# Cross-attention of a decoder layer: from bf16 parts stacked through HBM to fp32 in 32-row strips kept in SBUF

## Chip, core and metric

One core of a Trainium2 chip runs the whole layer as one program. The metric is the device time of one execution in microseconds.

## What is computed

A decoder layer on x of shape (2, 1024, 256), with 16 heads of 16: gated causal self-attention, then cross-attention on a context of 77 tokens, then a mixture of experts. Each has a residual and a layer norm behind it. The change is in the middle one:

```python
x = layernorm(x + self_attention(x))
qm = heads(x @ Wq.T + bq); km = heads(ctx @ Wk.T + bk); vm = heads(ctx @ Wv.T + bv)
scores = where(mask, qm @ km.T / sqrt(16), -1e8)      # (2, 16, 1024, 77)
x = layernorm(x + softmax(scores) @ vm @ Wo.T + bo)
x = layernorm(x + shared_expert(x) + routed_experts(x))
```

## The kernel before

Each engine's program is written by hand, with semaphores between them, and runs in the order in which it is written. The 16 heads of a batch are four groups of `GH = 4`; batch and group make `NN = 8` pairs. `n` in 0..3 counts chunks of 512 tokens (chunks 0 and 1 are batch 0), `QT = 8` query tiles of 128 make a sequence. `region_r`, `region_s`, `region_m`, `region_w` are SBUF areas shared by many tiles, and the profile names tiles by these.

Stages in order: QKV projections and splitting of queries and keys into three bf16 parts (0 to 84 us), the row maxima of the first pair, self-attention in a loop over pairs (to 378 us), the block norm 1 with the cross-attention's query projection, its row maxima, cross-attention, norm 2, then router and experts.

An fp32 product is made in bf16 by stacking six products of parts (`QUERY_PARTS`, `KEY_PARTS`) along the 96 rows that are contracted, three more rows for the mask's fill and three for the row maximum. For cross-attention, `split` (DVE) with `part1`, `part2` (ACT) and `part3` (GpSimd) makes the parts of a projected tile in three rotating buffers, `store_parts` writes them to `xq_parts_d` in HBM, and six DMAs of 512 KB for each batch (L519) read them into the stack `xq_all`. The context's keys go the same way (`stack_context`, L447 to L459). TensorE projects chunks 0 and 1, does the late half of self-attention's output projection (`out_projection`, L887), then chunks 2 and 3. `turn` (L1007) transposes normalised rows, and ACT copies them to `feat_b` (L774).

The softmax subtracts the row maximum inside the score matmul. TensorE computes scores in units (L1087; two query tiles, eight matmuls of 77 columns), DVE reduces each unit (L1469) into `ntop`, which is transposed (L1092), split and put into the stack by DMAs (L526). Then comes the loop `attention(CROSS, ...)` over 16 steps, one pair and one chunk each: scores of four heads (L920), two exponentials of two heads each on ACT (L756), values of four heads (L934), each head in a column strip of 32, the output's transpose, reciprocal, scaling and second transpose (L1377, L1379, L618, L1384), the store to `o_cross_d` (L416) and, after pair 4 and after the last, the loads for the next output projection (L431). SP issues all DMAs of this stage in one queue.

## Time and profile before

| | |
|---|---|
| median of 3 runs | 896.83 us (896.07 to 902.98) |
| profiled execution, its own time | 898.46 us |
| its span | 896.7 us |
| mean granted TensorE clock | 0.915 |
| busy: TensorE, DVE, ACT, GpSimd | 746.8, 486.4, 298.6, 182.8 us |
| DMA moved | 95.47 MB |

Times of rows are microseconds from the span's start. A matmul of fp32 has two records in the trace, one of bf16 has one. Granted clock 1.00 is 2.4 GHz, 0.50 is 1.2 GHz.

### The profile page before, as it was taken

Reading aid. Unit: us, or ns where it says so; the run is one execution under the profiler, and the core shown is the slowest. Engines: PE = TensorE matmul, PEld = TensorE weight load, DVE = VectorE, ACT = ScalarE, POOL = GpSimd, SP = SyncE. Lnnn points to the kernel's source line nnn. Section 1 sums busy time; section 2 is a strip of 40 time slices with the busy share of each in tenths; the row PEclk is TensorE's granted clock in tenths of the full one; section 3 lists DMA queues with packets and bytes.
Section 4 is the critical chain, followed back from the end, with each engine's and each line's share of the span. In section 5 each row is a group of like instructions: output and inputs, shape, how many; then the busy total and the mean of one; then the engine's idle time right before and its main releaser. Section 6 shows DMA issues by size and latency. Waiting matters only on the chain.

```text
span 896.7 us, 12708 instructions
## 1 busy us (share of the span) xinstructions
PE 746.8 (83%) x3690; PEld 383.1 (43%) x3691; DVE 486.4 (54%) x1000; ACT 298.6 (33%) x462; POOL 182.8 (20%) x213
## 2 busy tenths in 40 slices
PE   5967399899899899866315979799999999989996
PEld 2633033333333333343214228455656666655553
DVE  3747388888778884365325558531123333332556
ACT  2431035556455556632000951211112222211221
POOL 4422011221211212241300220075000000007600
PEclk9989589999999999979555998799999999999998
DMA  9476913474472523239791249962012222213401
GB/s 257 142 140 150 167 23 59 86 118 64 81 117 50 92 53 90 60 103 129 131 115 17 81 147 289 345 233 95 1 41 88 82 89 86 88 65 92 120 23 47
DMA packets 89809, 95.47 MB, mean 106 GB/s; under 512 B 35508, under 2 KB 77313, under 8 KB 87428
## 3 DMA queue, kind: packets, MB, share of 16 engines
q1 hardware_dynamic: 81917, 82.72, 39.5%
q0 software_dynamic: 3072, 8.39, 2.9%
q10 hardware_dynamic: 4776, 3.82, 2.0%
q8 instruction: 21, 0.34, 0.2%
q14 instruction: 23, 0.19, 0.1%
HBM read 57.70 MB, written 36.81 MB: 105 GB/s over the span
## 4 chain that ended last, share of the span: by engine, by line
PE 66%; DVE 12%; DMA 11%; issue 5%; ACT 3%; POOL 1%; SPq 1%; DVEq 0%; PEld 0%; ACTq 0%; POOLq 0%; PEldq 0%
PE PS L1130 12%; PE PS L1172 9%; PE PS L934 9%; PE PS L868 8%; PE PS L920 6%; PE PS L1140 6%; DVE tops L1311 6%; PE PS L1191 5%; DMA region_r<-xq_parts_d 3%; DMA xq_parts_d<-region_m 3%; PE PS L887 3%; PE PS L1025 2%; DVE region_s L1377 1%; PE PS L873 1%; PE PS L1162 1%
## 5 line engine op out<-in xcount | busy, mean ns | idle before, releaser
L756 ACT ACTIVATE region_r<-PS 128x1024 f32<-128x1024 f32 (+3 forms) x224 | 176.9, 839 | 136.2 <-PE PS L920 135.2
L1311 DVE TENSOR_REDUCE tops<-PS 128x1 f32<-128x512 f32 (+3 forms) x304 | 186.1, 655 | 54.7 <-PE PS L873 34.6
L868 PE MATMUL PS<-region_r 96*128 96x512 bf16 (+3 forms) x384 | 116.0, 347 | 29.2 <-DVE tops L1311 22.3
L1130 PE MATMUL PS<-feat_b,region_s 128*128 128x512 f32 (+1 forms) x256 | 116.9, 602 | 1.0 <-DVE region_m L1637 1.0
L920 PE MATMUL PS<-region_r 128*128 128x512 bf16 (+3 forms) x384 | 90.4, 333 | 13.8 <-DMA region_r<-region_r 12.9
L934 PE MATMUL PS<-region_r 128*32 128x512 f32 (+3 forms) x896 | 98.7, 514 | 0.4 <-ACT region_r L756 0.4
L868 PEld LDWEIGHTS PS<-region_r 96*128 96x128 bf16 x384 | 34.2, 99 | 134.4 <-DVE tops L1311 117.7
L1172 PE MATMUL PS<-region_r,region_m 128*128 x188 | 88.7, 594 | 0.5 <-ACT region_m L818 0.4
L628 POOL TENSOR_SCALAR_AFFINE_SELECT region_r<-region_r 128x512 f32<-128x512 f32 x64 | 40.6, 634 | 208.3 <-ACT region_r L756 208.3
L1585 DVE TENSOR_TENSOR region_w<-region_m,PS 128x512 f32<-128x512 f32 x32 | 21.9, 687 | 98.3 <-PE PS L1130 98.3
L1130 PEld LDWEIGHTS PS<-feat_b,region_s 128*128 128x128 f32 x256 | 49.3, 193 | 51.4 <-issue 50.0
L695 POOL DMA_INDIRECT region_r<-slots_y_d,slots_u x32 | 31.2, 975 | 196.0 <-DMA slots_y_d<-region_m 186.5
L1628 DVE TENSOR_TENSOR region_m<-region_m,PS 128x256 f32<-128x256 f32 x47 | 19.8, 421 | 88.1 <-ACT region_m L824 88.1
L808 ACT ACTIVATE region_m<-PS 128x512 f32<-128x512 f32 x32 | 19.1, 597 | 143.6 <-PE PS L1130 143.6
L1140 PE MATMUL PS<-region_s,region_w 128*128 128x256 f32 x256 | 59.9, 379 | 2.8 <-issue 2.8
L1087 PE MATMUL PS<-region_s,region_r 99*128 99x77 bf16 x256 | 22.0, 262 | 48.3 <-DMA region_r<-xq_parts_d 23.1
L1140 PEld LDWEIGHTS PS<-region_s,region_w 128*128 128x128 f32 x256 | 48.6, 190 | 21.7 <-issue 16.5
L920 PEld LDWEIGHTS PS<-region_r 128*128 128x128 bf16 x384 | 33.3, 99 | 40.2 <-issue 15.2
L1191 PE MATMUL PS<-region_r,region_m 128*128 x188 | 48.4, 380 | 1.5 <-DVE region_m L1632 1.5
L599 POOL TENSOR_TENSOR region_m<-region_m 128x512 bf16<-128x512 f32 x24 | 28.4, 1196 | 93.3 <-ACT region_m L729 93.3
L1191 PEld LDWEIGHTS PS<-region_r,region_m 128*128 128x128 f32 x188 | 35.6, 190 | 25.9 <-issue 23.5
L873 PE MATMUL PS<-causal_s,idb 128*128 128x128 bf16 (+2 forms) x176 | 45.3, 257 | 0.0
(141 smaller groups left out, 847.4 us busy)
## 6 DMA issues: line engine op xcount, KB each, us to landing
region_r<-in_rw_dram SPq DMA_DIRECT2D x12, 1024.0 KB, 12.3
region_r<-q_parts_d SPq DMA_DIRECT2D x48, 128.0 KB, 4.9
region_r<-k_parts_d SPq DMA_DIRECT2D x48, 128.0 KB, 8.5
...
```

What stands on the lines that cost most here:

```text
L628: pool.affine_select(out=blk, in_=blk, pattern=[[0, GH], [1, P]], compare_op=ALU.is_ge, fill=zero, base=0, channel_multiplier=-1).then_inc ...
L695: pool.indirect_dma_start(out=gathered[:, t, k, :], out_offset=None, in_=slots_y_d, in_offset=bass.IndirectOffsetOnAxis(ap=slots_u[:, k, t ...
L756: act.activation(probs[0:A.keys, st % A.slots, 2 * hp:2 * hp + 2, q0:CH], PS[0:A.keys, 2 + 2 * hp:4 + 2 * hp, q0:CH], ACT.Exp, scale=SCALE ...
L868: mm = pe.matmul(bank[:, a * w:(a + 1) * w], q_st[0:A.max_rows, p, h0 + a, i * P:(i + 1) * P], k_st[0:A.max_rows, p, h0 + a, kc * CH:kc * ...
L873: mm = pe.matmul(out_, idb[:], causal_s[:, 0:nh, :], start=False, stop=True, skip_group_check=True)
L920: mm = pe.matmul(PS[0:A.keys, 2 + h, q0:CH], keys, queries, start=True, stop=True)
L934: mm = pe.matmul(PS[32 * h:32 * h + 32, 6 + c, q0:CH], v_st[:, p, j, h, :], weights[:, st % A.slots, h, q0:CH], start=(j == 0), stop=(st = ...
L1130: mm = pe.matmul(PS[:, 2 * (h % 2) + w, :], ws[:, k, h * P:(h + 1) * P], feat_b[:, k, bass.ds(n * CH, CH)], start=(k == 0), stop=(k == KD ...
L1140: mm = pe.matmul(PS[:, 4 + u, 0:D], hidT[:, (h - 1) % 4, u * P:(u + 1) * P], sw3_s[:, h - 1, :], start=(h == 1), stop=(h == hs))
L1172: mm = pe.matmul(PS[:, 2 + p, :], xs_T[:, p, k * P:(k + 1) * P], w, start=(k == 0), stop=(k == KD - 1))
L1191: mm = pe.matmul(PS[:, 6 + p, 0:D], xs_hT[:, p, k * P:(k + 1) * P], w, start=(k == 0), stop=(k == KD - 1))
L1311: v.tensor_reduce(tops[:, h0:h0 + nh, i, kc], PS[:, bank0 + k % 2, 0:nh * w].rearrange("p (a w) -> p a w", a=nh), AX.X, ALU.max).then_inc( ...
```

## The change

Cross-attention keeps its queries in SBUF and in fp32. The query weights are padded on the host so that each head of 16 has 32 output columns (`_padded`); a group of four heads is then one projected tile of 128 rows, with head h in rows 32h to 32h+31. The four tiles of a chunk go to banks 6 and 7 in turn; DVE takes the even ones and ACT the odd ones, with the bias, into `xq_pad`. Row 16 of each strip holds the negated row maximum, row 17 the mask's fill, the rest is zero; `xk_pad` has the keys likewise, zero-filled to 128 keys. Nothing of queries or keys goes to HBM. Every score matmul reads one strip of 32 rows for queries and keys. `stack_context`, the bf16 parts, `xq_parts_d`, `xk_parts_d` and the class's cross-attention case are gone.

A maximum unit is now one group's four query tiles: 16 matmuls, one bank a head, one DVE reduction of 1232 elements. The eight units of batch 0 stand between the query tiles of chunks 2 and 3; the eight of batch 1 follow with two sets of banks. The 16 steps of attention are written out, with three pairs of score banks and four `probs` buffers.

```diff
+                if n in (NG, NN - 1):
+
+                    sync.wait_ge(xo_stored[c], 16 * (n + 1))
+                    load_output(oxT_in, o_cross_d, (0 if n == NG else CPB) + c)
...
+            pool.wait_ge(ctx_step, 8)
+            tiles = v_st[:, :, 0:(NN - 1) // RING + 1]
+            pool.memset(tiles[P // 2:P], 0.0).then_inc(xv_zero, 1)
+            pool.wait_ge(xv_zero, 1)
+            pool.memset(tiles[0:SKV, :, :, :, HD:HD + 1], 1.0).then_inc(xv_zero, 1)
+            pool.wait_ge(xv_zero, 2)
+            for n in range(NN):
+                stage_cross(n)
...
+            take_query(1)
+            for n in range(AHEAD, NCH):
+                take_turned(n1, n)
+                take_query(n)
...
+            def project_tile(n, m):
+
+                if m % 2 == 0:
+                    pe.wait_ge(xq_taken_v, 2 * n + m // 2)
+                else:
+                    pe.wait_ge(xq_taken_a, 2 * n + m // 2)
+                for k in range(KD):
+                    mm = pe.matmul(PS[:, 6 + m % 2, :], wq_s[:, k, m * P:(m + 1) * P], feat_b[:, k, n * CH:(n + 1) * CH],
+                                   start=(k == 0), stop=(k == KD - 1))
+                mm.then_inc(xq_projected, 1)
+
+            def cross_rows(n, h, tile, lo, hi):
+                return tile[ROW * h:ROW * (h + 1), n, lo:hi]
+
+            def cross_keys(n, h, keys):
+                return xk_pad[ROW * h:ROW * (h + 1), n // NG, n % NG, 0:keys]
+
+            def cross_unit(u, bank0):
+
+                n, half = u // 2, u % 2
+                for i in range(XU):
+                    for h in range(GH):
+                        lo = (XU * half + i) * P
+                        mm = pe.matmul(PS[:, bank0 + h, i * SKV:(i + 1) * SKV], cross_rows(n, h, xq_pad, lo, lo + P),
+                                       cross_keys(n, h, SKV), start=True, stop=True)
+                mm.then_inc(xunit_ready, 1)
...
+            for n in range(AHEAD):
+                turn(n1, n)
+            project_query(0)
+            for n in range(AHEAD, NCH):
+                out_projection(n1, n, wo_s, oT_in)
+            project_query(1)
...
+            pe.wait_ge(xq_taken_v, 2 * CPB)
+            pe.wait_ge(xq_taken_a, 2 * CPB)
+            for n in range(CPB):
+                for m in range(NG):
+                    u = NG * n + m
+                    if u:
+                        pe.wait_ge(xunit_taken, u)
+                    cross_unit(u, 0)
+                    if m == 0:
+                        turn(n1, AHEAD + n)
+                        pe.wait_ge(n1.turned_taken, KD * (AHEAD + n + 1))
+                    project_tile(AHEAD + n, m)
+            pe.wait_ge(xq_taken_v, 2 * NCH)
+            pe.wait_ge(xq_taken_a, 2 * NCH)
+            turn_cross_tops(0)
+            for u in range(XUNITS, 2 * XUNITS):
+                if u % 2 == 0:
+                    pe.wait_ge(xunit_taken, u - 1)
+                else:
+                    pe.wait_ge(xtop_taken, 1)
+                    pe.wait_ge(xunit_taken, u - 1)
+                cross_unit(u, 4 * (u % 2))
+            turn_cross_tops(1)
...
+            def cross_scores(k):
+                n, c = divmod(k, CPB)
+                if k:
+                    pe.wait_ge(xexp_done, 2 * k - 1)
+                for hp in range(2):
+                    q = 2 * k + hp
+                    for h in (2 * hp, 2 * hp + 1):
+                        mm = pe.matmul(PS[:, 2 * (q % 3) + h % 2, :], cross_keys(n, h, P),
+                                       cross_rows(n, h, xq_pad, c * CH, (c + 1) * CH), start=True, stop=True)
+                    mm.then_inc(xscores_ready, 1)
...
+            def cross_values(k):
+                n, c = divmod(k, CPB)
+                pe.wait_ge(xexp_done, 2 * (k + 1))
+                pe.wait_ge(xstaged, n + 1)
+                if k >= CPB:
+                    pe.wait_ge(xo_taken, k - 1)
+                for h in range(GH):
+                    mm = pe.matmul(PS[ROW * h:ROW * (h + 1), 6 + c, :], v_st[:, n % RING, n // RING, h, :],
+                                   xprobs[:, k % XSLOTS, h, :], start=True, stop=True, skip_group_check=True)
+                mm.then_inc(xvalues_done, 1)
...
+            pe.wait_ge(xtop_taken, B)
+            for k in range(ITEMS_X):
+                if k % (NG * CPB) == 0:
+                    pe.wait_ge(xtop_rows_in[k // (NG * CPB)], 16 * GH)
+                cross_scores(k)
+                if k:
+                    cross_values(k - 1)
+            cross_values(ITEMS_X - 1)
...
             def split_context():
 
                 v.wait_ge(small_in, SMALL)
                 v.tensor_copy(mask_b, mask_u[:]).then_inc(ctx_step, 1)
...
+                v.wait_ge(ctx_step, 1)
+
+                v.tensor_scalar(xk_keep, mask_b, xk_rows_s[:, 0:1], xk_rows_s[:, 1:2], ALU.mult, ALU.add).then_inc(ctx_step, 1)
+                v.wait_ge(ctx_step, 2)
+                v.wait_ge(pads_zero, 2)
+                for m in range(NG):
+                    v.wait_ge(ctx_ready, 2 * (m // 2) + 2)
+                    src = PS[:, 6 + m // 2, (m % 2) * B * SKV:(m % 2 + 1) * B * SKV].rearrange("p (b t) -> p b t", b=B)
+                    v.scalar_tensor_tensor(xk_pad[:, :, m, 0:SKV], src, bk_s[:, m:m + 1], xk_keep.rearrange("p (b t) -> p b t", b=B),
+                                           ALU.add, ALU.mult).then_inc(ctx_step, 1)
+
+            def take_context_values():
+                v.wait_ge(ctx_ready, NG + 1)
                 for b in range(B):
-                    v.tensor_tensor(xv_all[0:SKV, NG * b:NG * (b + 1), :], PS[0:SKV, 7, b * D:(b + 1) * D].rearrange("p (g r) -> p g r", g=NG),
+                    v.tensor_tensor(xv_all[0:SKV, NG * b:NG * (b + 1), :], PS[0:SKV, 6, b * D:(b + 1) * D].rearrange("p (g r) -> p g r", g=NG),
                                     bv_b[0:SKV].rearrange("p (g r) -> p g r", g=NG), ALU.add).then_inc(ctx_step, 1)
...
+            def cross_top(u, bank0):
+
+                cols = ntop[:].rearrange("p (h g i) -> p h g i", h=GH, g=NG)
+                e = u % XUNITS
+                v.wait_ge(xunit_ready, u + 1)
+                v.tensor_reduce(cols[:, :, e // 2, XU * (e % 2):XU * (e % 2 + 1)],
+                                PS[:, bank0:bank0 + GH, 0:XU * SKV].rearrange("p h (i w) -> p h i w", i=XU),
+                                AX.X, ALU.max, negate=True).then_inc(xunit_taken, 1)
...
+            take_query(0)
+            for n in range(AHEAD, NCH):
+                add_block(n1, n)
+            take_query(1)
+            for n in range(AHEAD, NCH):
+                normalise(n1, n)
...
+            for n in range(CPB):
+                for m in range(NG):
+                    cross_top(NG * n + m, 0)
+                    if m % 2 == 0:
+                        take_tile(AHEAD + n, m)
+            tops_ready(0)
+            take_tops(0)
+            for u in range(XUNITS, 2 * XUNITS):
+                cross_top(u, 4 * (u % 2))
+            tops_ready(1)
+            take_tops(1)
...
+    out = np.zeros((w.shape[0], NG, GH, ROW), np.float32)
+    out[..., 0:HD] = w.reshape(w.shape[0], NG, GH, HD)
+    return out.reshape(w.shape[0], NG * P)
```

TensorE, from the end of self-attention to the first cross-attention scores. L1066 and L1014 are the query projection, L1087 and L1030 the maximum units, L1007 and L956 the transposes of `turn`, L887 and L845 the output projection, L1092 and L1037 the turning of the maxima. Before:

```order
L1007 MATMUL PS<-idf,rows 128x128 x16
L1066 MATMUL PS<-feat_b,region_w 128x512 x8
L887 MATMUL PS<-region_w,feat_a 128x256 x16
L1007 MATMUL PS<-idf,rows 128x128 x8
L1066 MATMUL PS<-feat_b,region_w 128x512 x4
L1007 MATMUL PS<-idf,rows 128x128 x8
L1066 MATMUL PS<-feat_b,region_w 128x512 x4
L1087 MATMUL PS<-region_s,region_r 128x77 x128
L1092 MATMUL PS<-idf,ntop 128x128
L1087 MATMUL PS<-region_s,region_r 128x77 x128
```

And now, from the projection of chunk 1's tiles on (they and the first unit follow the output projection):

```order
L845 MATMUL PS<-region_w,feat_a 128x256 x16
L1014 MATMUL PS<-feat_b,region_w 128x512 x8
L1030 MATMUL PS<-region_s,region_r 128x77 x16
L956 MATMUL PS<-idf,rows 128x128 x8
L1014 MATMUL PS<-feat_b,region_w 128x512 x2
L1030 MATMUL PS<-region_s,region_r 128x77 x16
```

Units of 16 matmuls now alternate with projected tiles of two, and a turn stands ahead of each chunk's first tile.

DVE, chunks 2 and 3 of the first projections, with the context's keys and values (L1270) between. L1251 to L1273 before and L1255 to L1270 after are the context's. Before:

```order
L1266 TENSOR_TENSOR region_r<-rows,region_r 128x308
L1270 TENSOR_TENSOR region_s<-PS,rows 77x256 x2
L1273 TENSOR_SCALAR region_s<-rows 1x154 x3
L1291 TENSOR_TENSOR region_m<-PS,region_s 128x512 x2
L1288 TENSOR_TENSOR region_m<-region_m 128x512
L1294 COPY region_m<-PS 128x512
L1288 TENSOR_TENSOR region_m<-region_m 128x512
L1294 COPY region_m<-PS 128x512
L1288 TENSOR_TENSOR region_m<-region_m 128x512 x2
L1291 TENSOR_TENSOR region_m<-PS,region_s 128x512
```

And now:

```order
L1264 SCALAR_TENSOR_TENSOR region_s<-PS,bk_s,rows 128x2x77 x4
L1289 TENSOR_TENSOR region_m<-PS,region_s 128x512 x2
L1286 TENSOR_TENSOR region_m<-region_m 128x512
L1292 COPY region_m<-PS 128x512
L1286 TENSOR_TENSOR region_m<-region_m 128x512
L1292 COPY region_m<-PS 128x512
L1286 TENSOR_TENSOR region_m<-region_m 128x512 x2
L1270 TENSOR_TENSOR region_s<-PS,rows 77x256 x2
L1289 TENSOR_TENSOR region_m<-PS,region_s 128x512
```

The values' two additions moved from ahead of chunk 2's tiles to behind its last remainder; TensorE's chunk 3 waits for eight steps of `ctx_step` (ten before), the values' being the last two.

SP's queue, from the rows of the maxima to the expert weights. Before:

```order
L526 DMA region_r<-region_r 1x128x128 x6
L416 DMA o_cross_d<-region_s 128x512 x10
L431 DMA feat_a<-o_cross_d 128x1x512 x4
L416 DMA o_cross_d<-region_s 128x512 x6
L431 DMA feat_a<-o_cross_d 128x1x512 x4
L537 DMA region_s<-in_sw1_dram 128x2x1024
```

And now:

```order
L470 DMA region_r<-region_m 1x32x128 x8
L477 DMA o_cross_d<-region_s 128x512 x9
L415 DMA feat_a<-o_cross_d 128x1x512 x2
L477 DMA o_cross_d<-region_s 128x512
L415 DMA feat_a<-o_cross_d 128x1x512 x2
L477 DMA o_cross_d<-region_s 128x512 x5
L415 DMA feat_a<-o_cross_d 128x1x512 x2
L477 DMA o_cross_d<-region_s 128x512
L415 DMA feat_a<-o_cross_d 128x1x512 x2
L487 DMA region_s<-in_sw1_dram 128x2x1024
```

The loads are split in twos, one store ahead of each, and each now waits for its own store.

## Rows read from the trace of the kernel before

**Rows 1.** Table of stretches of core 0: busy time and instruction count of each engine.

```profile
378.40:391.20 12.80, 4.05 (x17) 3.14 (x18) 10.39 (x13) 2.25 (x5) 7.67 (x3) 0.66 0.34 113
418.50:439.00 20.50, 0.02 (x1) 0.00 (x1) 1.50 (x3) 0.81 (x2) 0.52 (x1) 0.62 0.98 131
439.00:453.90 14.90, 11.47 (x129) 8.52 (x129) 12.62 (x17) 0.97 (x2) 10.43 (x8) 0.50 0.68 118
453.90:477.00 23.10, 0.02 (x2) 0.02 (x2) 1.10 (x4) 0.00 (x0) 0.00 (x0) 0.50 0.92 99
...
491.70:529.20 37.50, 35.34 (x194) 8.79 (x192) 21.69 (x44) 34.36 (x35) 9.81 (x20) 0.95 0.30 105
529.20:537.80 8.60, 3.62 (x16) 2.86 (x16) 4.50 (x9) 0.15 (x1) 1.24 (x2) 0.90 0.36 138
```

**Rows 2.** Chain of waits, the cross-attention stage: start, length, what.

```profile
417.93 20.17 DMA xq_parts_d<-region_m
...
448.25 28.69 DMA region_r<-xq_parts_d
...
523.93 7.86 DMA o_cross_d<-region_s
...
538.28 5.99 PE PS L887 x16
```

**Rows 3.** Timeline, ACT's exponentials and DVE's maxima of cross-attention.

```profile
519.80 3.97 ACT L756 ACTIVATE region_r<-PS 77x1024 f32<-77x1024 f32 x4 [0.40 <-PE PS L920]
524.14 3.92 ACT L756 ACTIVATE region_r<-PS 77x1024 f32<-77x1024 f32 x4 [0.37 <-PE PS L920]
...
439.85 1.51 DVE L1469 TENSOR_REDUCE ntop<-PS 128x8 f32<-128x616 f32 x2 [0.31 <-PE PS L1087]
```

**Rows 4.** Chain of waits, TensorE's records in a row, of five kinds.

```profile
80.64 0.23 PE PS L868 x4
...
403.49 3.69 PE PS L887 x16
...
495.60 1.00 PE PS L934 x8
...
548.60 1.69 PE PS L1106 x16
...
583.42 3.43 PE PS L1130 x8
```

**Rows 5.** One values step: durations in ns, first and last start.

```profile
L934 PEld LDWEIGHTS PS<-region_r x8: 106/108/110, 120.8 to 120.8; 128*32 128x32 f32 x8
L934 PE MATMUL PS<-region_r x8: 592/604/617, 120.8 to 121.2; 128*32 128x512 f32 x8
```

**Rows 6.** Timeline before self-attention, several engines.

```profile
13.74 2.06 ACT L719 ACTIVATE region_s<-PS 128x512 f32<-128x512 f32 x4 [7.67 <-issue]
...
42.93 0.74 DVE L1270 TENSOR_TENSOR region_s<-PS,rows 77x256 f32<-77x256 f32 x2
...
58.80 0.63 ACT L725 ACTIVATE region_m<-region_m 128x512 bf16<-128x512 f32 x1 [9.60 <-DMA q_parts_d<-region_m]
...
59.46 0.69 DVE L1288 TENSOR_TENSOR region_m<-region_m 128x512 f32<-128x512 f32 x1 [9.73 <-ACT region_m L725]
...
57.88 3.78 PE L1025 MATMUL PS<-feat_a,rows 128*128 128x512 f32 x4 [6.30 <-DMA region_r<-k_parts_d]
```

**Rows 7.** Timeline, GpSimd and DVE at the start of norm 1.

```profile
380.29 3.51 POOL L668 MEMSET region_r<- 32x4096 f32 x1
...
381.01 7.18 DVE L1443 TENSOR_SCALAR rows<-rows,mean_var,rstd 128x256 f32<-128x256 f32 x4
...
388.31 1.38 DVE L1443 TENSOR_SCALAR rows<-rows,mean_var,rstd 128x256 f32<-128x256 f32 x4
...
397.65 0.74 DVE L1297 TENSOR_SCALAR region_m<-PS,bq_s 128x512 f32<-128x512 f32 x1
```

**Rows 8.** Table of stretches, self-attention's first maxima.

```profile
90.00:100.00 10.00, 5.80 (x15) 1.11 (x13) 7.19 (x15) 1.28 (x1) 0.00 (x0) 0.50 1.05 163
```

**Rows 9.** Groups by line, 475 to 545 us: the output's transposes.

```profile
L1377 DVE STREAM_TRANSPOSE region_s<-PS 128x512 f32<-128x512 f32 x16 | 11.4, 714 | 12.5 <-PE PS L934 12.3
```

**Rows 10.** Timeline, one values step of 128 columns.

```profile
124.09 0.43 PE L934 MATMUL PS<-region_r 128*32 128x128 f32 x8
```

461 lines of the change are left out of this document (184 added, 277 removed).

## Prediction

> **What bounds the kernel now.** I read the table of stretches first [rows 1], since the page's shares are means over stages that have different limits. Between the last self-attention values (378.4 us) and the first cross-attention scores (491.7) lie 113 us. In two of those stretches, 418.5 to 439 and 453.9 to 477, TensorE does nothing while the DMA engines are busy 0.98 and 0.92 of the time, and nearly everything after 418.5 runs at the low clock (granted 0.50, which is 1.2 of 2.4 GHz). The chain of waits [rows 2] names what ended those gaps: a store of query parts of 20.17 us and a load of 28.69. So the stage is bound by queries that leave for HBM in three bf16 parts and come back, six rows of parts deep. The row maxima run in between at half clock. The attention after it (491.7 to 529.2) is ACT's: 34.36 of 37.50 us busy, two exponentials for each of 16 items, four of them in 4.33 us from start to start, so 2.17 an item [rows 3]. A tail of 8.6 us follows, in which DVE waited for an output store of 7.86 us [rows 2].
>
> **What a matmul costs here.** The new path has twice the query projection and all of cross-attention in fp32, so TensorE's prices decide. An fp32 matmul is two records. Eight records of 512 columns take 3.43 us in a row [rows 4], so one projection tile (two matmuls, 4 records) is 1.72 us. With 16 columns to stream, 16 records take 1.69 us: 0.106 us each, the price of a 128-column fp32 weight load that nothing covers. Four fp32 matmuls in four *column* strips are different: the values step starts its 8 records between 120.8 and 121.2 us though each lasts 0.6, and the chain gives 1.00 us for all four [rows 4, 5]. One after another they would be 3.43.
>
> The changed kernel puts its four heads in four *row* strips of 32. Nothing in this trace runs in row strips. The ends are 0.86 us (two rounds of 0.43) and 3.43 for the four score matmuls. I take 1.0, the nearest row, the column strips. For a maximum unit (16 fp32 matmuls, 32 records) the ends are 32 × 0.106 = 3.4 us, one after another, and 8 × 0.106 = 0.85, four strips at once; I take 1.2 for 32 loads and matmuls that must also be issued. The Trainium skill, "TensorE: Matmul & The Clock Gate", section "Part 3: Packing small matmuls", gives 3.07 times for four row strips with K=32, N=512. By it the scores are 3.43 / 3.07 = 1.12, and 16 items cost 2 us more than by my 1.0.
>
> **Part by part**, against the profiled execution (898.46 us, span 896.7, against a median of 896.83).
>
> *1, before self-attention: +3.6.* ACT issues one more small DMA, taken at 0.5 us (13 of them lie between 5.66 and 13.69, each with its gap), ahead of the gate copies that release TensorE [rows 6]: +0.5. The context's values are now taken on DVE behind chunk 2's last remainder, which ended at 60.15 because its part had to wait for the long first stack load. TensorE's chunk 3 waits for eight context steps. It started at 57.88; it now waits for 60.15 plus two additions of together 0.74 [rows 6], so about 61.0: +3.1. It isn't hidden, since the maxima, the stores and the second and third stack load all hang behind chunk 3. The key projection's four more matmuls are 0.6 us in an interval where TensorE waits anyway, and DVE's shorter key work (seven operations become five) lies there too. The xk round trip sat beside TensorE work at 100 to 121: nothing gained. The weights are 512 KB bigger, but not needed before chunk 2.
>
> *2, start of the stage: −5.* At 381 DVE's first four normalisations took 7.18 us, not the 1.38 of four in the clear: two GpSimd memsets of 3.5 us each ran beside them [rows 7]. They are replaced by one of 1152 elements (1.0 us by 3.51 for 4096), a tiny one, and eight small copies, 3 us in all. Transposes are through at 386 instead of 391.2.
>
> *3, to the first unit.* Projection of chunk 0, 4 tiles, 6.9 plus 2 for a start at the low clock; two output projections 3.69 each [rows 4]; chunk 1, 6.9; ACT's last copy 0.7. From 386 that gives 409.9 (before: 439.0). DVE and ACT alternate on two banks; DVE's copy takes 0.74 [rows 7], ACT's is no longer, against 1.72 a tile, so they don't hold TensorE; the bf16 splits, whose chain filled these gaps, are gone.
>
> *4, woven units: 28.* Eight times (1.2 + 1.72) = 23.3; two turns with ACT's copies 2 × 2.15; waits 0.5. DVE's reduction of 1232 elements is 1.4 (two of 616 take 1.51 [rows 3]), covered by the tile of 1.72 behind each unit. Ends at 438.0, and 438.7 with the last copy. If the units took 0.85, this is 25; if 1.8, 33.
>
> *5, units of batch 1: 15.6.* One transpose and copy, 1.0; first unit 1.2; then DVE's pace, 8 × 1.42 = 11.4; 2 more if the clock falls, as it had by 90 to 100 us, where DVE's reductions paced TensorE [rows 8]. Ends at 454.3; tops 1.1, so scores start at 455.4. Before: 491.7. **Gain of parts 2 to 5: 36.3.** The six row DMAs become eight smaller ones; batch 0's land beside the units, batch 1's are needed eight items later.
>
> *6, attention: +0.7.* First scores at the low clock 2.0; 16 items at 2.2; last values 1.0: 38.2 against 37.5. ACT needs 1.93 an item, TensorE 1.0 + 1.0; scores of item k wait for the first exponential of k−1, so a fraction of their 1.0 shows, as now. The second load of ACT's table, inside the loop, goes with the loop. Bounds per item 2.05 and 2.6, thus −2.4 to +6.4.
>
> *7, tail: −5.* SP now waits for a store to land before each load of two DMAs, and later stores queue behind it; but it spreads the four loads that stood ahead of the 7.86 us store. The end needs two transposes of 0.71 [rows 9], a reciprocal, GpSimd's product and hand-overs, 2.5 to 3; with half of the queue's delay I take 4.5 in place of 8.6, and 1 of the 2.4 us that the next output projection lost at the low clock (5.99 us against 3.69 [rows 2, 4]). So −4.1 and −1; bounds zero and −7. Everything later is unchanged; the shared weights follow the last load as before and were not waited for.
>
> Sum: +3.6 − 36.3 + 0.7 − 5.1 = −37.1. 898.5 − 37.1 = 861.4; less the 1.6 us that the profiled execution lies over the median, **860 us**.
>
> **Rivals.**
> *A, the strips stream together but their weight loads go one by one.* A unit is then 3.4: woven +17.6, batch 1 +13 (27.2 on TensorE in place of 14.6), scores wait for the first four loads, 16 × 0.4 = +6. About **897**, no change; with part of it at the low clock up to 925. For it: a row strip's load is 128 columns, while the loads seen side by side [rows 5] are 32 columns each. Against it: those eight all started at 120.8, at 0.11 us each.
> *B, slower: row strips don't overlap at all.* Units as in A, and every item needs 3.43 + 1.0 = 4.43 on TensorE instead of 2.2: +35.7. **926.** It decides on the four score matmuls: attention is TensorE's as soon as they and the values exceed 2.2 us, and each tenth more costs 1.6. With A's units the whole gain is gone at 1.6 us for four scores, with the forecast's units at 3.3.
> *C, units bound by issue.* Four bf16 matmuls with their loads took 0.23 us [rows 4]; if this 0.058 is what one costs to issue, 32 need 1.85 a unit, woven +5.2 and batch 1 +2: 867. Against it: eight values records of 128 columns occupy 0.43 us in all [rows 10], and one of them lasts 0.285, so their starts lie 0.02 apart. The Trainium skill, the same page, section "Wait — 56ns, not 53.3ns?", has about 62 ns a matmul with hardware decoding off; by it a unit takes 2.0 and the time is 870. C has 0.05, inside the forecast's range.
> *D, the queue gives the tail back*: SP's blocking waits stall DVE on both o_nrm halves, part 7 becomes zero, and ACT waits a few us for them: 868. Inside the range too.
>
> **Chances.** Forecast with C and D 0.72, own range 848 to 874. A 0.16 (half of it under 896), B 0.07, and 0.05 between forecast and A, when loads overlap in part. To leave out no more than 2 in 10 the range goes from 847 to 894. A change of 1%, 9 us, is about what a measurement of this kernel can tell from none. Faster by over 1% (under 888): 0.80; within: 0.09; slower: 0.11.
>
> **What the profile after would show.** Chunk 3's projection starts near 61 (part 1). No DMA of query parts; first unit near 413.5 (409.9 plus part 1). Eight score records in 1.0 us, a unit's 32 records in 0.9 to 1.8. Scores start near 459, an item takes 2.2, first row addition near 501.5. The forecast fails if the score line's mean spacing is near 0.4 us a record, if the clock stays at 1.2 GHz through the woven units, or if DVE, not TensorE, paces them.

## The result, and the profile after

The changed kernel takes **870.49 us** (median of 4 runs, 868.49 to 874.69) against 896.93 for the kernel before on the same chip: a ratio of 0.9698 with a 95% interval of 0.9656 to 0.9741. That is 26.4 us less, where 37 were forecast; the time lies inside the range and above the forecast of 860 by 10. The profiled execution took 871.3 us (span 869.5, mean granted clock 0.942 against 0.915).

The stretches of the changed kernel that answer to [rows 1] and [rows 7], in a table of windows: length, busy us of TensorE, weight loads, DVE, ACT and GpSimd (instructions), then the granted clock, the DMA engines' share and GB/s.

```profile
383.00:390.00 7.00, 3.95 (x17) 3.13 (x18) 4.58 (x13) 2.07 (x5) 5.04 (x12) 0.78 0.29 91
390.00:412.00 22.00, 21.13 (x73) 12.24 (x75) 11.37 (x36) 3.94 (x7) 3.62 (x2) 0.99 0.09 31
412.00:440.00 28.00, 25.81 (x304) 14.74 (x300) 15.50 (x15) 4.91 (x8) 4.68 (x2) 1.00 0.01 2
440.00:456.00 16.00, 12.92 (x262) 11.84 (x262) 11.93 (x10) 1.29 (x2) 0.00 (x0) 0.65 0.02 5
456.00:466.00 10.00, 8.89 (x40) 1.82 (x40) 0.97 (x2) 4.79 (x5) 0.62 (x1) 0.53 0.03 8
466.00:498.00 32.00, 28.79 (x220) 6.29 (x216) 19.59 (x38) 27.12 (x29) 8.07 (x13) 1.00 0.31 107
498.00:507.00 9.00, 3.85 (x20) 2.96 (x16) 4.23 (x8) 0.39 (x1) 1.24 (x2) 0.96 0.41 148
```

The two holes of [rows 1], with an idle TensorE and the DMA engines at 0.98 and 0.92, are gone: from 412 to 440 TensorE is busy 25.81 of 28 us at full clock while the DMA share is 0.01. The chain of waits shows what stands in the place of [rows 2] (start, length, what):

```profile
411.75 1.13 PE PS L1030 x32
...
414.64 1.98 PE PS L1014 x4
416.63 1.06 PE PS L1030 x32
...
444.47 8.96 PE PS L1030 x160
...
489.53 5.47 DMA o_cross_d<-region_s
496.27 5.69 DMA o_cross_d<-region_s
506.16 2.00 DMA o_cross_d<-region_s
509.45 5.67 DMA o_cross_d<-region_s
515.76 5.95 DMA feat_a<-o_cross_d
521.76 3.73 PE PS L845 x16
```

In its first part the chain is almost all TensorE; at the end of the attention five DMAs make up most of it, where [rows 2] had one of 7.86 us. Laid against the kernel before, the difference of the spans splits so:

| stretch | before | after | difference | forecast |
|---|---|---|---|---|
| start to self-attention's last values | 378.4 | 382.8 | +4.4 | +3.6 |
| to the first cross scores | 113.3 | 73.1 | −40.2 | −36.3 |
| to the last values | 37.5 | 42.3 | +4.8 | +0.7 |
| to the first row addition | 8.6 | 9.0 | +0.4 | −4.1 |
| to the token count | 36.4 | 38.3 | +1.9 | −1.0 |
| to the end | 322.6 | 324.0 | +1.4 | 0 |
| span | 896.7 | 869.5 | −27.2 | −37.1 |

The gain that was sought is there, and larger than forecast. What is missing was lost behind it, in the attention and its tail. The first line carries luck: in eight profiles whose code is the same up to there (the changed kernel and the experiments that edit only later parts), self-attention's last values end between 379.4 and 383.4. So does the line "to the end": over all fourteen profiles that stretch takes 322.3 to 322.7 us in the six in which the clock stays at 1.00 behind the token count until shortly before the end, the kernel before among them, and 323.2 to 324.5 in the eight that have one more stretch at 0.50 there, the changed kernel among them (from 554 us on). Experiments with the same code at that place stand on both sides, *scores_half* with 322.3 and *filler* with 324.2, so the +1.4 is no fixed cost of the change.

### The profile page after: what moved, and what is told of

It reads as the page before. It is cut to its first block, busy times and chain, and to the rows that moved or that the text cites. A ratio compares the mean times of both kernels' runs of the same rounds, so it can differ in the third digit from the quotient of the medians.

```text
span 869.5 us, 13088 instructions
## 1 busy us (share of the span) xinstructions
PE 766.1 (88%) x4050; PEld 392.8 (45%) x4051; DVE 470.1 (54%) x963; ACT 293.3 (34%) x453; POOL 169.7 (20%) x206
## 4 chain that ended last, share of the span: by engine, by line
PE 46%; DVE 4%; DMA 3%; ACT 2%; issue 1%; SPq 0%; DVEq 0%; ACTq 0%
PE PS L1136 12%; PE PS L1178 9%; PE PS L1146 6%; PE PS L1197 5%; PE PS L1014 3%; DMA o_cross_d<-region_s 2%; PE PS L1030 2%; PE PS L1077 2%; PE PS L845 1%; PE PS L1168 1%; PE PS L1187 1%; ACT region_r L747 1%; PE PS L956 1%; PE PS L1112 1%; DMA feat_a<-o_cross_d 1%
## 5 line engine op out<-in xcount | busy, mean ns | idle before, releaser
L700 ACT ACTIVATE region_r<-PS 128x1024 f32<-128x1024 f32 (+2 forms) x192 | 146.0, 809 | 129.8 <-PE PS L873 129.3
L1136 PE MATMUL PS<-feat_b,region_s 128*128 128x512 f32 (+1 forms) x256 | 117.6, 605 | 0.8 <-DVE region_m L1667 0.8
L887 PE MATMUL PS<-region_r 128*32 128x512 f32 (+3 forms) x768 | 81.5, 498 | 0.0
L576 POOL TENSOR_SCALAR_AFFINE_SELECT region_r<-region_r 128x512 f32<-128x512 f32 x64 | 40.6, 635 | 204.9 <-ACT region_r L700 204.9
L1136 PEld LDWEIGHTS PS<-feat_b,region_s 128*128 128x128 f32 x256 | 49.8, 195 | 51.8 <-issue 50.3
L1146 PE MATMUL PS<-region_s,region_w 128*128 128x256 f32 x256 | 60.4, 382 | 2.8 <-issue 2.8
L1146 PEld LDWEIGHTS PS<-region_s,region_w 128*128 128x128 f32 x256 | 48.7, 191 | 21.7 <-issue 16.5
L1197 PEld LDWEIGHTS PS<-region_r,region_m 128*128 128x128 f32 x188 | 35.6, 190 | 25.9 <-issue 23.4
L974 PE MATMUL PS<-feat_a,rows 128*128 128x512 f32 x64 | 34.1, 684 | 13.8 <-issue 13.8
L1178 PEld LDWEIGHTS PS<-region_r,region_m 128*128 128x128 f32 x188 | 32.0, 190 | 23.4 <-issue 23.4
```

Of the source, the lines that this page charges most:

```text
L576: pool.affine_select(out=blk, in_=blk, pattern=[[0, GH], [1, P]], compare_op=ALU.is_ge, fill=zero, base=0, channel_multiplier=-1).then_inc ...
L700: act.activation(probs[:, st % A.slots, 2 * hp:2 * hp + 2, q0:CH], PS[:, 2 + 2 * hp:4 + 2 * hp, q0:CH], ACT.Exp, scale=SCALE).then_inc(s.e ...
L887: mm = pe.matmul(PS[32 * h:32 * h + 32, 6 + c, q0:CH], v_st[:, p, j, h, :], weights[:, st % A.slots, h, q0:CH], start=(j == 0), stop=(st = ...
L974: mm = pe.matmul(PS[:, m, :], wqkv_s[:, k, m * P:(m + 1) * P], feat_a[:, k, n * CH:(n + 1) * CH], start=(k == 0), stop=(k == KD - 1))
L1136: mm = pe.matmul(PS[:, 2 * (h % 2) + w, :], ws[:, k, h * P:(h + 1) * P], feat_b[:, k, bass.ds(n * CH, CH)], start=(k == 0), stop=(k == KD ...
L1146: mm = pe.matmul(PS[:, 4 + u, 0:D], hidT[:, (h - 1) % 4, u * P:(u + 1) * P], sw3_s[:, h - 1, :], start=(h == 1), stop=(h == hs))
```

## The experiments

Twelve kernels, each the changed kernel with the edit shown (edits are abridged: "..." and words in place of code). Each was timed in 4 runs beside 7 of the kernel before on the same chip; the ratio is to the latter. Medians of different edits are compared with the 870.5 of the changed kernel; they come from different chips, and differences of under some 3 us between them decide nothing.

### tail_queues: the loads of the output on other queues

```
 SP     for k in range(ITEMS_X): store k
-           if n in (NG, NN - 1):
-               sync.wait_ge(xo_stored[c], 16 * (n + 1))
-               load_output(oxT_in, o_cross_d, ...)
 POOL   scale_cross(k)
+       if n == NG + 1:                       # items 10, 11: chunks 0, 1
+           pool.wait_ge(xo_stored[c], 16 * (NG + 1)); the two loads, on POOL's queue
 ACT    after the last exponential
+       for c in range(CPB): act.wait_ge(xo_stored[c], 16 * NN); the loads of chunks 2, 3
```

> The four loads of the cross output leave SP's queue: chunks 0 and 1 are issued by POOL behind items 10 and 11, chunks 2 and 3 by ACT behind its last exponential; SP has the stores alone. Theory (the stores wait behind the loads in one queue, as in the changed kernel's rows: DVE waited 2.59, 5.15 and 0.43 us for stores before L1508, and chunk 3's load landed at 521.7, 14.6 us after the first row addition at 507.20): the three waits go, the last values (498.1) are followed by the first addition after 2.5 to 3.5 us instead of 9.1, chunk 3 is no longer waited for; 6 to 9 us less, 862 to 864 us. Rival (the 16 transfer engines are what is short, whatever the queue: a load takes 5.7 us and slows the stores beside it as much): the waits stay at 5 us or more in all, and the time is 868 to 871 us. Second rival: the issues on POOL delay its scalings or ACT's issues its first square root, and the waits only change their name: no change either.

Measured: 873.99 us (872.48 to 877.2), ratio 0.9749 (0.9699 to 0.9799): slower than the changed kernel by 3.5. First the changed kernel's own timeline, what DVE waited for (in brackets: idle time and its releaser):

```profile
495.09 0.71 DVE L1508 STREAM_TRANSPOSE region_s<-region_s 128x512 f32<-128x512 f32 x1 [2.59 <-DMA o_cross_d<-region_s]
...
502.06 0.71 DVE L1508 STREAM_TRANSPOSE region_s<-region_s 128x512 f32<-128x512 f32 x1 [5.15 <-DMA o_cross_d<-region_s]
...
506.56 0.71 DVE L1508 STREAM_TRANSPOSE region_s<-region_s 128x512 f32<-128x512 f32 x1 [0.43 <-DMA o_cross_d<-region_s]
507.20 1.38 DVE L1341 TENSOR_TENSOR rows<-PS,rows 128x256 f32<-128x256 f32 x4
```

With the loads gone from SP's queue, the 5.15 us wait went too, and the first addition came 4.6 us behind the last values instead of 9.0. So far the theory. But the time was lost again further on. Timeline, SP's and ACT's issues:

```profile
502.93 0.95 SPq L483 DMA_DIRECT2D region_s<-in_sw_dram  x2
...
503.39 2.69 ACTq L761 DMA_DIRECT2D feat_a<-o_cross_d  x4
```

And the chain of waits of the same run:

```profile
504.12 14.09 DMA feat_a<-o_cross_d
518.25 5.91 PE PS L858 x16
```

A load of 256 KB that took 5.95 us in the changed kernel took 14.09. SP was free sooner, because nothing made it wait, and sent out the weights of the feed-forward part, 1 MB each: two half a microsecond ahead of the loads, a third and the first of the routed experts' right behind. In the changed kernel the same queue that delayed the stores had also kept the weights behind the loads. So the first rival has a part in it, though not where it was looked for: the stores' waits did shrink, and the transfers' rivalry hit the loads. The second rival has a part too: ACT's first square root came 5.1 us behind the first addition (507.46 and 502.41), in the changed kernel 3.1. Here the late load hides that; in the next run it shows.

### tail_guard: the same, with the weights behind the loads

```
 SP     sync.wait_ge(bias_added, NT // TPC)
+       for c in range(CPB):
+           sync.wait_ge(oxT_in[CPB + c], 16 * KD)
        the weights' DMAs
```

> As with the loads on POOL's and ACT's queues, and SP issues the feed-forward weights only when the loads of chunks 2 and 3 have landed. With the loads moved alone, DVE's store waits shrank from 8.2 to 3.0 us and the first row addition came at 502.41 instead of 507.20, but the weights' 1 MB transfers went out at 502.93, ahead of the loads of chunks 2 and 3 (503.39), and chunk 2's output projection waited 7.48 us for its load; the whole took 3.5 us longer. Theory (the weights' transfers took the engines from the loads): without them the loads land 3 to 6 us after their issue, chunk 2 starts at about 509 instead of 518, and the whole is 862 to 866 us. Rival (loads on these queues are slow in themselves, or the weights, issued some 5 us later, are then waited for): chunk 2 at 515 or later, or a new wait before the shared experts, and 870 us or more.

Measured: **863.25 us** (860.0 to 865.97), ratio 0.9623 (0.9585 to 0.966): 7.2 less than the changed kernel. Timeline, DVE, ACT and SP:

```profile
495.35 0.71 DVE L1523 STREAM_TRANSPOSE region_s<-region_s 128x512 f32<-128x512 f32 x1 [1.48 <-DMA o_cross_d<-region_s]
...
498.81 1.38 DVE L1356 TENSOR_TENSOR rows<-PS,rows 128x256 f32<-128x256 f32 x4
...
499.79 2.56 ACTq L763 DMA_DIRECT2D feat_a<-o_cross_d  x4
...
503.73 0.30 ACT L721 ACTIVATE std<-mean_var,eps_s 128x4 f32<-128x4 f32 x1
...
509.63 0.91 SPq L485 DMA_DIRECT2D region_s<-in_sw_dram  x2
```

The last values ended at 494.85, the first addition followed after 4.0 us, and chunk 2's output projection began at 506.48, behind the transposes and not behind its load. The weights were issued 10.8 us behind the first addition, in the changed kernel 9.3, and still nobody waited for them. From the last values to the token count are 41.9 us, where the changed kernel has 47.2 and the kernel before 44.9. The queue's order had thus taken 5.3 us, nearly all in front of the first addition. Behind it the stretch is 38.0 us against 38.3: chunk 3's load is no longer waited for, but ACT, which now issues the four loads, loads its table and takes the first square root only after them, 4.9 us behind the first addition instead of 3.1. Only −3.0 of the forecast −5.1 against the kernel before is reached, and no run has the loads on a queue that holds back neither the stores nor ACT.

### scores_half: each half of the scores waits for its own banks

```
 def cross_scores(k):
-    if k:
-        pe.wait_ge(xexp_done, 2 * k - 1)
     for hp in range(2):
         q = 2 * k + hp
+        if q > 2:
+            pe.wait_ge(xexp_done, q - 2)
```

> In the attention each half of an item's scores waits only for the exponential that frees its own two banks; in the changed kernel both halves wait for the first exponential of the item before. There an item takes 2.31 us: TensorE 1.07 for the scores, 1.07 for the values and 0.17 waiting, ScalarE 1.94 and 0.37 waiting. Theory (the wait costs the 0.17, then TensorE's 2.14 is the bound): 2.14 to 2.20 us an item, 3 to 5 us less in all, 866 to 868 us. Rival one (ScalarE becomes the bound): 1.97 us an item, 9 to 10 us less. Rival two (the two halves no longer run side by side in the array, each takes about 1 us): 3.0 us an item, 20 us more.

Measured: 867.33 us (866.1 to 868.37), ratio 0.9669 (0.9624 to 0.9713). The changed kernel's items, in the timeline:

```profile
461.19 1.94 ACT L747 ACTIVATE region_r<-PS 128x1024 f32<-128x1024 f32 x2 [1.26 <-PE PS L1077]
...
465.08 1.94 ACT L747 ACTIVATE region_r<-PS 128x1024 f32<-128x1024 f32 x2 [1.95 <-PE PS L1077]
...
482.36 1.14 PE L1077 MATMUL PS<-region_r,region_s 32*128 32x512 f32 x8 [0.17 <-ACT region_r L747]
...
483.43 1.07 PE L1088 MATMUL PS<-region_r 128*32 128x512 f32 x8
483.59 1.94 ACT L747 ACTIVATE region_r<-PS 128x1024 f32<-128x1024 f32 x2 [0.37 <-PE PS L1077]
```

From one L1077 to the next are 2.31 us: 1.07 of scores, 1.07 of values and 0.17 of waiting, all on TensorE. ACT waits 0.37 each time. With the edit:

```profile
480.01 1.94 ACT L747 ACTIVATE region_r<-PS 128x1024 f32<-128x1024 f32 x2 [0.29 <-PE PS L1077]
480.91 1.30 PE L1077 MATMUL PS<-region_r,region_s 32*128 32x512 f32 x8
...
482.14 1.07 PE L1088 MATMUL PS<-region_r 128*32 128x512 f32 x8
482.15 1.94 ACT L747 ACTIVATE region_r<-PS 128x1024 f32<-128x1024 f32 x2 [0.20 <-PE PS L1077]
```

TensorE now has no wait left, and an item takes 2.14 to 2.22 us: the theory, with TensorE as the bound. ACT never became it (rival one), and the halves still ran side by side (rival two). From first scores to last values the stretch fell from 42.3 to 41.1 us in the profile. The rows explain 1.2 of the 3.2 us between the medians; the rest is not shown to be the edit's.

### ctx_wait: chunk 3's wait one tile later

```
-                if last:
-                    first_units(range(0))
                 pe.wait_ge(xT_in[n], 16)
                 for m in range(4):
                     ... tile m of the projection
+                    if last and m == 0:
+                        first_units(range(0))
```

> PE's wait for the context values (and the first stack) is moved behind the first tile of chunk 3. In the changed kernel chunk 3 starts at 63.39 us, right behind the context values at 62.55 to 63.29; before the change it started at 57.88, and 2.2 us of the 5.5 between them come from the start of the program. Theory (this wait is what costs the other 3.3 us): chunk 3 starts at about 60, and self-attention's last values come 2 to 3 us earlier than at 382.8; the whole 868 us. Rival (the units behind the first tile wait for the same thing, and self-attention's start is covered by the DMA wait of 12.7 us ahead of it): chunk 3 starts earlier, but self-attention's end moves by less than 1 us, and the whole stays at 870.

Measured: 866.02 us (864.41 to 868.23), ratio 0.9665 (0.962 to 0.971). Timeline of the changed kernel, what answers to [rows 6]:

```profile
61.94 0.69 DVE L1286 TENSOR_TENSOR region_m<-region_m 128x512 f32<-128x512 f32 x1 [10.71 <-ACT region_m L669]
62.55 0.74 DVE L1270 TENSOR_TENSOR region_s<-PS,rows 77x256 f32<-77x256 f32 x2
...
63.39 3.75 PE L974 MATMUL PS<-feat_a,rows 128*128 128x512 f32 x4 [8.52 <-issue]
...
69.61 3.50 PE L974 MATMUL PS<-feat_a,rows 128*128 128x512 f32 x4
```

And with the wait moved:

```profile
55.29 1.88 PE L972 MATMUL PS<-feat_a,rows 128*128 128x512 f32 x4
63.31 0.58 PE L826 MATMUL PS<-region_r 96*128 96x128 bf16 x4 [6.15 <-issue]
...
65.73 2.81 PE L972 MATMUL PS<-feat_a,rows 128*128 128x512 f32 x4
```

The tile starts at 55.3, which not only undoes the change's delay but is better than the 57.88 of [rows 6], where the same wait held for the stack. The units behind it start at 63.3, when the context values are in, but the tile of 3.75 us at the low clock is out of their way, and the second tile starts 3.9 us earlier. This is more than chance: self-attention's first top rows go out at 100.2 to 102.1 us in the four profiles that have this edit, and at 103.1 to 106.4 in the eight whose code is the changed kernel's up to there; the means are 3.3 apart. The rest of the question stays open: self-attention's last values end at 377.2 to 384.3 in the four and at 379.4 to 383.4 in the eight, 1.1 us apart in the mean, near the rival's "less than 1". So the 4.5 us between the medians can't be put down to the edit.

### small_late: three of ACT's loads behind chunk 0

```
-for dst, src in small: act.dma_start(...)
+for dst, src in small[:11]: act.dma_start(...)
 ... the gate copies, chunk 0's parts
+for dst, src in small[11:]: act.dma_start(...)
```

> ScalarE issues the last three of its fourteen small loads (w_out, w_q, w_o) behind chunk 0's splits instead of ahead of the four gate copies. In the changed kernel the issues end at 15.84 us and the first projection starts at 18.06; before the change 13.69 and 15.90. Theory (the first projection follows the issues): it starts at 15.4 to 16, 2 to 2.6 us earlier, and that is kept to self-attention's end but for what its DMA waits cover: 1 to 2 us less in all, 868.5 to 869.5. Rival (three issues of 0.5 to 1.5 us each now delay the splits of chunk 1): no change at the end.

Measured: 869.15 us (867.78 to 869.95), ratio 0.9692 (0.9647 to 0.9737). The first projection started at 15.34 instead of 18.06 us, and chunk 3's at 63.38 as against 63.39. What chunk 3 waits for is DVE's remainder of item 11 (61.93 here, 61.94 there), whose part waits for a store behind the first stack load's transfers; the 2.7 us are gone by then. Inconclusive as a gain, clear as to the place: the longer row of issues at the start, +2.2 us at the first projection, isn't what delays the stage.

### unwoven: the units of batch 0 behind the projections

```
-    for each unit u of batch 0: cross_unit(u, 0); (a turn, if m == 0); project_tile(AHEAD + n, m)
+    for n in range(CPB): turn(n1, AHEAD + n); project_query(AHEAD + n)
+    for u in range(XUNITS): cross_unit(u, 4 * (u % 2))     # waits for the maximum of unit u - 2
```

> The eight row-maximum units of batch 0 run behind the projections of batch 1 instead of between them, in two halves of PSUM in turn like those of batch 1. In the changed kernel the woven stretch took 27.6 us (411.75 to 439.3), and the eight units of batch 1, alone, 14.5 (440.41 to 454.9), at VectorE's pace. Theory (weaving hides VectorE's maxima behind the projections): 8 tiles and two turns take 19 to 20 us, the units then 12 to 14.5 in the open, so 4 to 7 us more, 874 to 878 us. Rival (TensorE is the bound of both, so the order is worth nothing): within 1 us of 870.

Measured: 878.84 us (871.84 to 880.54), ratio 0.9781 (0.9735 to 0.9826). The units of batch 0 stand in the open, at full clock and at DVE's pace, one each 1.35 us:

```profile
430.42 1.13 PE L1030 MATMUL PS<-region_s,region_r 32*128 32x77 f32 x32 [0.62 <-DVE ntop L1460]
```

From self-attention's last values to the first scores are 77.1 us instead of 73.1: the weaving is worth 4.0 in the profile. The profiled execution happened to be the fastest of the four (871.84, the others 877 to 881), and by the medians it is worth 8. The other three had a mean granted clock of 0.931 to 0.934 where the profiled one had 0.942; in which stretch, no record shows.

### strips_in_turn: all products of one strip after each other

```
-                for i in range(XU):
-                    for h in range(GH):
+                for h in range(GH):
+                    for i in range(XU):
```

> In each of the 16 row-maximum units the loops are exchanged: the eight products of one head, all in one strip of 32 rows, follow each other, where the changed kernel goes from strip to strip with every instruction. A unit of 32 records takes 1.06 us in the changed kernel. Theory (products in different strips run side by side only where they stand next to each other in the order): 3 to 4.2 us a unit, 2 to 3 us more in each of the 8 units of batch 0 and 1.2 to 2.4 in each of batch 1, 25 to 44 us more in all. Rival (the instructions follow each other at 0.033 us whatever strip they use): 1.06 us a unit and 870 us.

(A unit has four products, eight records, for each head.) Measured: **912.99 us** (908.3 to 914.38), ratio 1.0167 (1.013 to 1.0203): 42.5 us more, by the order of two loops. A unit at the low clock and one at full clock:

```profile
418.64 4.81 PE L1030 MATMUL PS<-region_s,region_r 32*128 32x77 f32 x32
...
437.40 2.65 PE L1030 MATMUL PS<-region_s,region_r 32*128 32x77 f32 x32
```

2.65 us for the 32 records that took 1.06. In the single records of the changed kernel four, one of each strip, start within 0.02 us, and such fours follow each other at 0.11 us. Here the records of one strip start 0.11 us apart, and by their starts the next strip's set in after five of its eight, so that about two strips run together. The overlap on which the whole change rests is thus one of neighbours in the order. Each strip also writes a bank of its own, so the run alone can't tell strips from banks; but the values, four column strips that all write one bank, run side by side too (1.07 us for four). The stretch from first unit to first scores doubled, 44.1 to 87.8 us. The granted clock was lower besides: six of the eight woven tiles L1014 took 3.1 to 3.8 us instead of 1.9, and from 470 to 490 us it stood at 0.50 while TensorE's records show it busy all the time. Why it fell, no run tests. The Trainium skill, "TensorE: Matmul & The Clock Gate", section "Part 3: Packing small matmuls — row/col tiling", says that a weight load overlaps with running matmuls only where its row group is another one; the trace agrees with that rule.

### memset_back: the two fills of the kernel before

```
+    pool.memset(region_r[STACK:P, probs_at:probs_at + 4096], 0.0)
+    pool.memset(region_r[P // 2:P, probs_at:probs_at + 4096], 0.0)
     pool.memset(tiles[P // 2:P], 0.0)
```

(Their semaphores, and ACT's wait for them ahead of the first exponential, are left out here.)

> Two fills as in the kernel before (32 and 64 partitions by 4096 fp32) run on POOL behind self-attention, here on the exponentials' tile, which is overwritten later; nothing else is changed. In the kernel before they took 3.51 and 3.54 us, four normalisations on VectorE beside them took 7.18 us instead of 1.38, and the turn was done 13.0 us behind self-attention's last values against 7.2 in the changed kernel. Theory (the fills were the cause): the four normalisations take about 7 us again, and the time is 5 to 6 us longer, 875 to 877 us. Rival (the normalisations were slow for another reason that the change also removed, as the copies on POOL or the loads of that time): 1.4 us for the four, and 870 to 871 us.

Measured: 878.46 us (876.69 to 880.79), ratio 0.9793 (0.9762 to 0.9824). Timeline, DVE:

```profile
382.43 7.99 DVE L1441 TENSOR_SCALAR rows<-rows,mean_var,rstd 128x256 f32<-128x256 f32 x4
```

The four normalisations take 7.99 us beside the fills and 1.44 without, and the first unit comes 35.6 us behind self-attention's last values instead of 28.9. Theory shown: 6.7 us for two fills of 3.5 us each, on an engine that nobody waits for there. (The medians are 8.0 apart.) The single records show how: each of the first three normalisations ends 0.15 us behind a fill that ran beside it (385.36 behind 385.21, 388.96 behind 388.81, 390.10 behind 389.95), as if it waited the fill out. That is part 2 of the prediction, and the cause of [rows 7].

### filler: idle products between the units of batch 1

```
+                for i in range(3):
+                    for h in range(GH):
+                        pe.matmul(<77 columns that nothing reads>, cross_rows(...), cross_keys(...))
                 cross_unit(u, 4 * (u % 2))            # u of batch 1
```

> Ahead of each of the eight units of batch 1, twelve more products of the same kind go into columns of PSUM that nothing reads; nothing else is changed. In the changed kernel TensorE waits for VectorE between these units (1.44 us a unit on VectorE), its clock falls to 0.5 in that stretch (eight units took 14.5 us), and the attention's first three items, at the low clock, took 3.19, 3.89 and 2.25 us where later ones take 2.31. Theory (the clock falls because TensorE idles between the units): it stays at 1.0, the units take 1.5 to 1.6 us each, the attention's first item 2.4, and 3 to 5 us are gained, 866 to 868 us. Rival (the clock falls anyway): each unit then takes 1.06 x 2 plus 0.4 x 2, near 3 us, and the whole 8 to 10 us more, 879 us.

Measured: 870.84 us (868.42 to 873.08), ratio 0.9694 (0.9666 to 0.9722): nothing. Table of windows:

```profile
440.00:450.00 10.00, 9.27 (x301) 8.91 (x304) 6.50 (x6) 1.92 (x2) 0.00 (x0) 1.00 0.05 11
...
456.00:466.00 10.00, 8.22 (x33) 1.93 (x33) 1.44 (x4) 3.88 (x4) 0.55 (x1) 0.50 0.03 8
```

And the timeline, idle products (L1069), DVE's maximum and a unit (L1030):

```profile
449.43 0.91 PE L1069 MATMUL PS<-region_s,region_r 32*128 32x77 f32 x24
449.56 1.44 DVE L1463 TENSOR_REDUCE ntop<-PS 128x16 f32<-128x1232 f32 x1 [0.28 <-PE PS L1030]
450.13 1.10 PE L1030 MATMUL PS<-region_s,region_r 32*128 32x77 f32 x32
```

The clock did stay at 1.00 through the units, where it had been 0.65. But a unit with its filling took 1.7 us, hardly less than one at the low clock without (1.8: five took 8.96), and at 456 the clock fell all the same. The filling itself is the reason: twelve idle products take 0.7 us, the unit 0.9 to 1.1 behind them, and this sum, not DVE's 1.44, is now the pace; DVE waits for TensorE at nearly every unit (0.28 above). Fewer idle products might have kept the clock and gained something (in *unwoven* full-clock units without filling took 1.35 us); no run tested it. Of the theory the clock came true and the gain did not; the rival's fall did not come. In front of the attention stand the last maximum, a transposition and a copy, in which TensorE is idle twice, 1.61 and 0.38 us.

### three, five, six: the edits together

*three*: scores_half, ctx_wait, tail_guard. *five*: these, small_late and filler. *six*: these, and idle products also in the two pauses before the attention:

```
+            pe.wait_ge(xunit_taken, 2 * XUNITS - 1)
+            idle_products(6)
             turn_cross_tops(1)
+            idle_products(3)
```

> Three edits together: each half of the scores waits for its own banks (867.3 us alone, 3.2 less than the changed kernel), the wait for the context values stands behind chunk 3's first tile (866.0 alone, 4.5 less), and the loads of the cross output go by POOL and ACT with the weights behind them. If they act at places of their own, 870.5 - 3.2 - 4.5 - 5 to 8 for the tail = 855 to 858 us. Rival (an earlier attention only meets the stores, whose pace then sets the end): 861 to 864.

> The three edits of the run before, the three small loads behind chunk 0 (1.3 us less alone, within what a run can tell), and the twelve idle products ahead of each unit of batch 1. If all act: 855 to 858 less 1 and less 3 to 5, so 850 to 854 us. If the clock falls in the unit stretch in spite of them: 862 to 866.

> The five edits of the run before, and idle products also behind the last unit (24, about 1.6 us) and behind the second transposition of the maxima (12, 0.8 us), in banks that nothing reads. With idle products between the units alone the granted clock stayed at 1.0 through the unit stretch (0.5 to 0.75 without), but the units took 1.7 us each all the same, and the clock was at 0.50 from 456 us on, behind a stretch of 1.61 and one of 0.38 us in which TensorE had nothing to do. Theory (that pause is what lets the clock fall at the attention's start): scores take 1.1 to 1.3 us from the first item on in place of 2.1, the first exponentials start 1 us earlier behind the maxima, the first three items take 2.2 us each in place of about 3.6, 2.9 and 2.2, and 3 to 4 us are gained, 854 us against 857.7. Rival (the attention's own first items let it fall, since TensorE waits for ScalarE there, or the fall was under way before the pause): the first items at the low clock as before, 857 to 858.

| | us (4 runs) | ratio to before (95%) | first scores to last values | last values to first addition |
|---|---|---|---|---|
| changed kernel | 870.49 | 0.9698 (0.9656 to 0.9741) | 42.3 | 9.0 |
| three | 859.75 (858.02 to 863.63) | 0.9573 (0.955 to 0.9597) | 40.9 | 3.8 |
| five | 857.67 (856.96 to 858.6) | 0.956 (0.9539 to 0.958) | 40.6 | 3.8 |
| six | 858.41 (856.88 to 860.27) | 0.9555 (0.9517 to 0.9593) | 36.7 | 4.0 |

*three* was expected at 855 to 858 and is 10.7 below the changed kernel where the single edits sum to 14.9; with the medians' uncertainty that is additive within some 4 us. In the profile of *three* the attention takes 1.4 us less than in the changed kernel, and the stretch from the last values to the token count 6.7 less (40.5 and 47.2). *five* is the fastest median, 40.3 us under the kernel before, but within noise of *three* and above its 850 to 854. *six* shows what the pause does. Table of windows:

```profile
454.00:456.00 2.00, 1.97 (x53) 1.62 (x53) 1.24 (x2) 0.00 (x0) 0.00 (x0) 1.00 0.00 0
456.00:458.00 2.00, 2.00 (x28) 0.87 (x24) 0.00 (x0) 0.65 (x1) 0.00 (x0) 1.00 0.07 16
458.00:460.00 2.00, 1.73 (x14) 0.46 (x12) 0.00 (x0) 2.00 (x3) 0.00 (x0) 1.00 0.10 25
460.00:470.00 10.00, 10.00 (x80) 2.60 (x72) 6.30 (x12) 8.85 (x10) 2.49 (x4) 1.00 0.20 75
```

In *five* the clock was 0.50 for 10 us from the pause on. Here it stays at 1.00 from the units through the attention, the first exponential follows 1.1 us behind the first scores instead of 2.1, and the attention takes 36.7 us against 40.6: the theory, at the size that it named. The whole is no faster, though: in the profiles the unchanged self-attention ended 4.8 us later in *six* than in *five* (381.98 and 377.23). Behind it *six* is 3.3 us shorter. Over the four runs of each, 857.67 and 858.41 us with ratios of 0.956 and 0.9555, no difference shows. That the attention gains 3.9 us is shown in one profile of each; that the kernel does, is not.

## Why the prediction was right, and what it mis-sized

**Bound, and parts 2 to 5: right.** The round trip through HBM went, and TensorE took its place. Forecast −36.3, measured −40.2. The fills beside the normalisations are shown as the cause of the slow start (−5 forecast; the projection begins 7.2 us behind self-attention's last values against 13.0). Chunk 0's projection needed 7.05 us and not 8.9, since the clock stood at 1.00 from 390.3 on, behind 4.0 us of transposes mostly at the low clock; that is 2 of the 3.9 us. In part 5 the "2 more if the clock falls" were needed: eight units took 14.5 us by 14.6 forecast, but at the low clock TensorE set their pace and not DVE (five units in 8.96 us, 1.79 each, DVE's maximum 1.44). The woven stretch took 27.6 us by 28 forecast; a unit 1.06 by 1.2.

**What a matmul costs: right, and it decided.** Four score products in row strips took 1.07 us against 3.43 one after another [rows 4], so 3.2 times, where the forecast took 1.0. The Trainium skill's 3.07 times for this packing ("TensorE: Matmul & The Clock Gate", "Part 3: Packing small matmuls — row/col tiling") would give 1.12: the trace agrees within 5%. Rivals A and B (loads or strips one by one) fell with the units' 1.06 us, and *strips_in_turn* comes near to rival A made to order: 2.65 us a unit where A had 3.4, and 913 us, where A forecast 897 to 925. Rival C needed 1.85 us a unit and fell too. (In rival B, "with the forecast's units at 3.3" is a slip: 37 us over 16 items are 2.3 each, which the four scores reach at 3.5 us. Nothing hangs on it.)

**Part 1: right in mechanism, its size within luck.** Chunk 3 waits for the context values: they came at 62.6 to 63.3, and chunk 3 at 63.39, against 57.88 in [rows 6]: +5.5 and not +3.1. The rest was put down to the one extra issue at 0.5 us; the row of issues in fact ended 2.15 us later, because single issues took 1.6 and 1.5 us. But *small_late* showed that those 2 us don't arrive at chunk 3. What does is DVE's last remainder, which the prediction left where it was: it started at 61.94 and not at 59.46, 2.5 us later, because the store that its part waits for landed later. Why, no run shows. By self-attention's end it was +4.4 against +3.6.

**Part 6 failed in size: "+0.7", measured +4.8.** "First scores at the low clock 2.0; 16 items at 2.2": the first term stood (2.1), but only for the first. At the low clock the next items took 3.19, 3.89 and 2.25 us from exponential to exponential, 2.7 more than three at 2.2; the prediction had the low clock for the scores and none for the values and the items behind. *six* prices the whole low-clock stretch at 3.9. Then each later item takes 2.31 and not 2.2, 12 times 0.11 = 1.3. The bound was also named wrongly: "ACT needs 1.93 an item, TensorE 1.0 + 1.0" made the two nearly equal and put the rest down to scores that show behind ACT; the rows have TensorE at 1.07 + 1.07 and waiting 0.17, ACT at 1.94 and waiting 0.37, and since each waits for the other neither reaches its own time. *scores_half* brings an item to 2.18, close to TensorE's own 2.14.

**Part 7 failed: "−5", measured +2.3 (+0.4 and +1.9).** The prediction weighed this and split the difference ("with half of the queue's delay"), with the full loss as rival D, at 868. D came true: SP's wait for a store, then its load, held the stores behind it, and DVE waited 8.2 us for them. It was worse than D at one place: the last store before chunk 3's load queued behind chunk 2's load (5.67 us), so chunk 3's output projection waited 0.71 us for its load at 521.7. *tail_guard* shows the loss in front of the first addition to be the queue's doing, 5.0 of the 9.0 us there. Of the +1.9 behind it *tail_guard* gives back 0.3, because a late square root took the load's place, and *three* 1.5; the rest is not pinned to the queue. Of the 9.9 us between forecast and result in the spans, part 7 accounts for 7.4, part 6 for 4.1, part 1 for 0.8 and the stretch behind the token count for 1.4; parts 2 to 5 gave 3.9 more than forecast. That the total lies only 10 us off is so in part because these errors had different signs.

**What stays open.** The last 1.4 us, behind the token count, are one stretch of low clock: in the chain one piece each of L1146 and L1136 takes 2.44 and 4.65 us where the kernel before has 1.97 and 3.43, together 1.7. Since profiles with the same code there have it or lack it, it is no fixed cost of the change; what brings it about is open. So is what the clock lost in three of the four runs of *unwoven*, and why the store ahead of chunk 3 landed later.
